# A vision tower's middle norm and FFN: two stages become one, with alternating units

## The edit

Middle norm and FFN become one stage without a block boundary. The order of the FFN's units changes: two hidden tiles alternate over one token block, then over the next, so that the first two units need only the first four tiles of tokens. The norm of token block 0 stands ahead of the units, that of blocks 1 to 3 between the instructions of units 0 to 5 (three windows of two units). Old h is turned by products of `hhi` and `hlo` with an fp32r identity, both added in the same PSUM bank; GpSimd's sums fall away, and so do the second copies of the turned tiles (`turned`). `pg` and `pu` have one PSUM bank each in place of two, `po` two in place of four; the weights have three slots, w_down two. The mixer's block loads the first FFN weights. The loop is unrolled; w_down's products are given out as two tiles of 128 tokens in each unit.

```diff
--- before.py
+++ after.py
@@ -781,6 +781,11 @@
                         sp.wait_ge(s["wohi"], 2 * pair + 2)
                         sp.wait_ge(s["wolo"], 2 * pair + 2)
                         load_wo(pair + 1)
+            sp.wait_ge(s["whi"], NJ)
+            sp.wait_ge(s["wlo"], NJ)
+            sp.wait_ge(s["par"], NJ)
+            sp.dma_start(wst[:, 0:2 * E], d["w_ffn"][0]).then_inc(s["w"], 16)
+            sp.wait_ge(s["w"], 16 * NJ)
 
...
-def phase_norm(nc, d, g):
+def phase_norm_ffn(nc, d, g, out):
...
+        PAIR = 2 * NT
+        PAIRS = NM // 2
+        WSLOTS = 3
+        whi = sb("f_whi", [P, WSLOTS, 2 * E], F32R)
+        wlo = sb("f_wlo", [P, WSLOTS, 2 * E], F32R)
+        wohi = [two(g.w2hi[:, 0:2 * E]), sb("f_wohi1", [P, 2, E], F32R)]
+        wolo = [two(g.w2lo[:, 0:2 * E]), sb("f_wolo1", [P, 2, E], F32R)]
+        ys = [sb(f"f_ys{i}", [P, 4, TBW], F32R) for i in range(2)]
+        identr = sb("nm_ident", [P, P], F32R)
+        pg = bank("f_pg")
+        pu = bank("f_pu")
+        po = [bank(f"f_po{i}") for i in range(2)]
+        ph = [bank(f"nm_h{i}") for i in range(2)]
+        pt = [ctx.enter_context(nc.psum_tensor(f"nm_t{i}", [P, KE, P], F32)) for i in range(2)]
+        pv = po[0][:, 0:2 * TT].rearrange("p (t n) -> p t n", n=2)
+        WINDOWS = NT - 1
...
+        def unit(k):
+
+            return k // PAIR * 2 + k % 2, k % PAIR // 2
+
+        def there(k):
+            return 0 <= k < FUNITS
+
+        def products(k):
+
+            odd, first = (k - 2, 2) if k % 2 else (k - 1, 0)
+            if not there(odd):
+                return []
+            return [(odd, CP * (odd // 2) + m, CP * unit(odd)[1] + m, m) for m in (first, first + 1)]
...
+        @block.gpsimd
+        def _(pool):
+            def split_w(m):
+                pool.wait_ge(s["whi"], m + 1)
+                nc.gpsimd.tensor_tensor(wlo[:, m % WSLOTS], wst, whi[:, m % WSLOTS].bitcast(F32), ALU.subtract).then_inc(s["wlo"], 1)
+
+            for m in range(NM):
+                split_w(m)
+
+        @block.tensor
+        def _(pe):
+            def project(k, part, out):
+                m, tb = unit(k)
+                return split_matmuls(nc, out, whi, wlo, g, lambda x, c: x[:, m % WSLOTS, E * part + P * c:E * part + P * (c + 1)],
+                                     lambda h, c: h[:, c, TBW * tb:TBW * tb + TBW])
+
+            def old(n):
+
+                if n >= TT:
+                    return
+                wait(pe, s["x"], n - 1)
+                for c in range(KE):
+                    for half in (g.hhi, g.hlo):
+                        mm = nc.tensor.matmul(ph[n % 2][:, P * c:P * c + P], tile(half, n)[:, c, :], identr[:],
+                                              start=half is g.hhi, stop=half is g.hlo)
+                mm.then_inc(s["H"], 1)
+
+            def back(n):
+
+                pe.wait_ge(s["n"], n + 1)
+                wait(pe, s["lo"], n - 1)
+                for c in range(KE):
+                    mm = nc.tensor.transpose(pt[n % 2][:, c, :], g.acc[:, n, P * c:P * c + P], g.ident[:])
+                mm.then_inc(s["B"], 1)
+
+            pe.wait_ge(s["one"], 1)
+            for n in range(TT):
+                mm = nc.tensor.matmul(pv[:, n, :], g.sqa[:].rearrange("p t n -> p (t n)")[:, P * n:P * n + P], ones[:],
+                                      start=True, stop=True)
+            mm.then_inc(s["pv"], 1)
+            pe.wait_ge(s["identr"], 1)
+            for n in range(6):
+                old(n)
+            for n in range(3):
+                back(n)
+            old(6)
+            back(3)
+            old(7)
+            for k in range(FUNITS + 2):
+                n = CP * (k // 2) + CP
+                in_window = k < 2 * WINDOWS
+                if there(k):
+                    m, tb = unit(k)
+                    if k < 2 * NT:
+                        pe.wait_ge(s["lo"], CP * tb + CP)
+                    if k % PAIR < 2:
+                        pe.wait_ge(s["whi"], m + 1)
+                        pe.wait_ge(s["wlo"], m + 1)
+                    wait(pe, s["sg"], k)
+                    project(k, 0, pg[:]).then_inc(s["Ag"], 1)
+                    if in_window and k % 2 == 0:
+                        back(n)
+                        back(n + 1)
+                    if in_window and k % 2 == 1:
+                        back(n + 3)
+                        old(n + 6)
+                        old(n + 7)
+                    wait(pe, s["y"], k)
+                    project(k, 1, pu[:]).then_inc(s["Au"], 1)
+                    if in_window and k % 2 == 0:
+                        old(n + 4)
+                        old(n + 5)
+                        back(n + 2)
+                for odd, at, n, m in products(k):
+                    pair = odd // PAIR
+                    pe.wait_ge(s["yhi"], odd + 1)
+                    pe.wait_ge(s["ylo"], odd + 1)
+                    pe.wait_ge(s["wohi"], pair * 2 + 2)
+                    pe.wait_ge(s["wolo"], pair * 2 + 2)
+                    wait(pe, s["acc"], at - 1)
+                    cols = slice(P * m, P * m + P)
+                    for e in range(2):
+                        for a, b in ((0, wohi), (1, wohi), (0, wolo)):
+                            mm = nc.tensor.matmul(po[m % 2][:], ys[a][:, (odd - 1 + e) % 4, cols], b[pair % 2][:, e, :],
+                                                  start=(e == 0 and a == 0 and b is wohi), stop=(e == 1 and b is wolo))
+                    mm.then_inc(s["po"], 1)
+
...
+            def take_root(x, tb):
+                act.wait_ge(x.s_var, tb + 1)
+                nc.scalar.activation(x.root[:, at_of(tb)], x.var[:, at_of(tb)], ACT.Sqrt).then_inc(x.s_root, 1)
+
+            def scaled(x, n, signal):
+                act.wait_ge(x.s_rs, n // CP + 1)
+                nc.scalar.activation(g.acc[:, n, :], g.acc[:, n, :], ACT.Identity, bias=x.mrs[:, n:n + 1],
+                                     scale=x.rs[:, n:n + 1]).then_inc(s[signal], 1)
+
+            def new(n):
+
+                act.wait_ge(s["B"], n + 1)
+                nc.scalar.activation(tile(g.hhi, n), pt[n % 2][:], ACT.Copy).then_inc(s["hi"], 1)
+
+            def gate(k):
+                act.wait_ge(s["Ag"], k + 1)
+                wait(act, s["y"], k - 1)
+                nc.scalar.activation(sg[:, k % 2, :], pg[:], ACT.Silu).then_inc(s["sg"], 1)
+
+            def round_y(k):
+                act.wait_ge(s["y"], k + 1)
+                wait(act, s["po"], CP * ((k - 4) // 2 + 1))
+                nc.scalar.activation(ys[0][:, k % 4], y[:, k % 2], ACT.Copy).then_inc(s["yhi"], 1)
+
+            nc.scalar.activation(identr[:], g.ident[:], ACT.Copy).then_inc(s["identr"], 1)
+            split_w(0)
+            act.wait_ge(s["rms"], 1)
+            nc.scalar.activation(rroot[:], rvar[:], ACT.Sqrt).then_inc(s["rroot"], 1)
+            take_root(mid, 0)
+            for n in (0, 1):
+                scaled(mid, n, "n")
+            new(0)
+            scaled(mid, 2, "n")
+            new(1)
+            scaled(mid, 3, "n")
+            split_w(1)
+            new(2)
+            new(3)
+            for k in range(FUNITS):
+                window = k // 2 + 1
+                n = CP * window
+                if k < 2 * WINDOWS and k % 2 == 0:
+                    take_root(mid, window)
+                    scaled(mid, n, "n")
+                    scaled(mid, n + 1, "n")
+                if k < 2 * WINDOWS and k % 2 == 1:
+                    new(n + 2)
+                for tb in range(NT):
+                    if complete(k - 1) == tb:
+                        take_root(last, tb)
+                    if complete(k - 2) == tb:
+                        for t in tiles_of(tb):
+                            scaled(last, t, "n_act")
+                gate(k)
+                if k < 2 * WINDOWS and k % 2 == 0:
+                    new(n)
+                    scaled(mid, n + 2, "n")
+                    new(n + 1)
+                    scaled(mid, n + 3, "n")
+                if k < 2 * WINDOWS and k % 2 == 1:
+                    new(n + 3)
+                if k % PAIR < 2:
+                    pair, e = k // PAIR, k % PAIR
+                    act.wait_ge(s["wo"], pair * 16 + 16)
+                    wait(act, s["po"], PAIR * 2 * (pair - 1))
+                    nc.scalar.activation(wohi[pair % 2][:, e], wost[:, e], ACT.Copy).then_inc(s["wohi"], 1)
+                if split_at(k) < NM:
+                    wait(act, s["Au"], k)
+                    split_w(split_at(k))
+                round_y(k)
+            take_root(last, NT - 2)
+            for t in tiles_of(NT - 2):
+                scaled(last, t, "n_act")
+            take_root(last, NT - 1)
+            for t in tiles_of(NT - 1):
+                if t not in ON_VECTOR:
+                    scaled(last, t, "n_act")
...
+            def residual(n):
+
+                dve.wait_ge(s["H"], n + 1)
```

(244 more changed lines are left out.)

119 lines of the change are left out of this document (removed).

## The program it belongs to

```python
h = tok(x, ...)                                  # (2048 tokens, 512)
# attn = the mixer: y (2048, 4096), gated; its own RMS norm at the end:
yf = y * silu(gate)
yn = norm_w * (yf * rsqrt(mean(yf * yf) + EPS))
attn = yn @ W_out.T                              # (2048, 512)
h = layernorm(h + attn)                          # the middle norm
gated = silu(h @ w_gate.T) * (h @ w_up.T)        # hidden width 2048
h = layernorm(h + gated @ w_down.T)
```

## Where the time went without the edit

| | us |
|---|---|
| time, median of 3 runs | 2015.32 (2013.34 to 2017.77) |
| the profiled execution's own time | 2014.05 |
| its span | 2012.3 |
| TensorE busy with products | 1875.0 (93%) |
| TensorE loading weights | 1513.9 (75%) |
| VectorE busy | 1376.3 (68%) |
| ScalarE busy | 688.4 (34%) |
| GpSimd busy | 562.5 (28%) |

### One profiled run, no edit

The page is one execution under the profiler, slowest core; times in us unless marked ns, Lnnn a source line. Parts: engine busy times, 40 slices in busy tenths (PEclk is TensorE's granted clock), DMA queues, the critical chain, the costliest instruction groups (busy, mean ns, idle before and its releaser), DMA issues. The chain is left out here.

```text
span 2012.3 us, 34408 instructions
## 1 busy us (share of the span) xinstructions
PE 1875.0 (93%) x12980; PEld 1513.9 (75%) x12980; DVE 1376.3 (68%) x2185; ACT 688.4 (34%) x1119; POOL 562.5 (28%) x394
## 2 busy tenths in 40 slices
PE   0687999999999999999999999999689999999997
PEld 0455778887887888788788878877568888888885
DVE  8856888788888888888888888787733333333336
ACT  1755433333333333333343333333331112111214
POOL 5751332332233233233332332332510000000000
PEclk9998999999999999999999999999789999999999
DMA  1612111111111111111211211200010001000102
GB/s 42 138 45 81 53 52 48 49 55 48 50 51 52 50 50 43 60 50 39 64 50 38 65 50 38 60 32 17 11 51 13 21 31 31 21 21 21 31 1 84
DMA packets 51999, 90.85 MB, mean 45 GB/s; under 512 B 15760, under 2 KB 16656, under 8 KB 51728
## 3 DMA queue, kind: packets, MB, share of 16 engines
q1 hardware_dynamic: 51856, 88.90, 14.4%
HBM read 74.72 MB, written 5.77 MB: 40 GB/s over the span
## 5 line engine op out<-in xcount | busy, mean ns | idle before, releaser
L918 POOL TENSOR_TENSOR M<-Z,G 128x512 f32<-128x512 f32 x128 | 164.5, 1285 | 815.9 <-DVE Z L858 815.9
L873 DVE SCALAR_TENSOR_TENSOR cv<-ph,par_j,cv 128x506 f32<-128x506 f32 (+2 forms) x384 | 285.4, 743 | 15.1 <-ACT cv L805 6.0
L420 PE MATMUL pg<-hhi,whi 128*128 128x512 f32 x512 | 212.8, 416 | 0.0
L420 PE MATMUL ph<-hhi,whi 128*128 128x512 f32 x512 | 201.1, 393 | 5.6 <-DVE wlo L836 3.7
L1326 DVE TENSOR_TENSOR f_y<-f_sg,f_pu 128x512 f32<-128x512 f32 x64 | 44.0, 688 | 233.5 <-PE f_pu L420 229.0
L420 PE MATMUL pg<-hhi,wlo 128*128 128x512 f32 x512 | 201.3, 393 | 0.0
L420 PE MATMUL ph<-hhi,wlo 128*128 128x512 f32 x512 | 200.6, 392 | 0.0
L420 PE MATMUL ph<-hlo,whi 128*128 128x512 f32 x512 | 200.1, 391 | 0.0
L420 PE MATMUL pg<-hlo,whi 128*128 128x512 f32 x512 | 199.8, 390 | 0.0
L805 ACT ACTIVATE cv<-ph,par_j 128x512 f32<-128x512 f32 x128 | 99.7, 779 | 254.7 <-PE ph L420 254.7
L823 ACT ACTIVATE hs<-cv 128x512 f32<-128x512 f32 x128 | 80.8, 631 | 281.2 <-DVE cv L873 281.2
(11 more groups left out here) (220 smaller groups left out, 3965.2 us busy)
## 6 DMA issues: line engine op xcount, KB each, us to landing
dec<-decay SPq DMA_DIRECT2D x256, 128.0 KB, 2.9
stage<-in_w_mix SPq DMA_DIRECT2D x32, 516.0 KB, 4.2
Vs<-V SPq DMA_DIRECT2D x64, 128.0 KB, 2.3
wost<-in_w_out SPq DMA_DIRECT2D x16, 512.0 KB, 3.7
stage<-in_w_ffn SPq DMA_DIRECT2D x16, 512.0 KB, 3.4
f_wost<-in_w_down SPq DMA_DIRECT2D x8, 512.0 KB, 3.5
out<-acc SPq DMA_DIRECT2D x3, 1024.0 KB, 4.2
x<-in_x SPq DMA_DIRECT2D x1, 1024.0 KB, 4.9
```

Of the source, the lines that this page charges most:

```text
L420: mm = nc.tensor.matmul(out, w_of(w, k), h_of(h, k), start=(k == 0 and n == 0), stop=(k == KE - 1 and n == 2))
L873: stt(cv[:, :, late:], projected[:, :, 0:H - late], par[:, j % 4, tap:tap + 1], cv[:, :, late:], ALU.mult, ALU.add).then_inc(s["conv"], 1)
L918: tt(M[:], Z[:], g.G[:, CP * tb:CP * tb + CP, :].unsqueeze(1).to_broadcast([P, 2, CP, CHUNK]), ALU.mult).then_inc(s["M"], 1)
```

## Forecast, written ahead of the run

A chain through VectorE and ScalarE bounds the gap before the FFN, then TensorE sets the end. -34 + 15 + 8 - 4 = -15 us, perhaps some more: 1998 us, 8 times in 10 between 1985 and 2010.

## On the chip

Run time stayed within half a per cent, down by 0.40%.

Five runs took 2007.21 us in the median (2003.9 to 2007.88), five of the kernel before 2014.11 us (2011.07 to 2017.77). The ratio is 0.9960, with a 95% interval of 0.9947 to 0.9973: faster by 0.4%, where 0.86% was forecast. The profiled execution has a span of 2004.9 us, 7.4 us less than that of before (2012.3).

A forecast was written before the change was run, and what follows sets the result against it.

The forecast's parts named there:

- The early start: FFN unit 0, behind the mixer, needs only tiles 0 to 3: starts at about 1438 us, 34 us earlier.
- The turning in the windows: Between the first six units TensorE turns 12 new tiles (48 transposes) and 8 old (64 products): some 15 us.
- The waits: In each of three windows, VectorE's 15 to 18 us of work against TensorE's 16 to 20: about 8 us.
- The clock: At the FFN's start, the lower clock is left sooner: perhaps some more gain beyond -15 us, no size given.
- The strongest way to be slower: Waits between first units keep TensorE at the lower clock: 43 us of products take 87, ends about 2040 us; slower 0.06.
- The end: At the loop's end, where TensorE has 6.08 us of work in 10, unrolling wins 4 us.

## Afterwards

### Why the prediction was right or wrong

The direction was right, and 2007.21 us lies in the range of 1985 to 2010 us, but near its upper end: the time fell by 6.9 us in the medians, less than half of the 17 us forecast. The sum was -34 (earlier start) + 15 (turning between the units) + 8 (waits) - 4 (end) = -15 us, with some more from the clock. Read from the traces in the same order it is -30.2 + 12.7 + 8.8 - 5.2, with 4.7 us more for the lower clock and 1.7 us of small steps: -7.5 us, against -7.4 between the spans.

**The main cause.** The FFN starts 30.2 us sooner (1441.44 against 1471.64 us), but its first six units, with the norm between them, take 73.9 us where their products need 43.5; only about 5 us at the end come on top. That the windows (three stretches of two units, with the norm of one token block in each) hand the start back was tested directly: with the norm of all blocks ahead of unit 0, and all else as changed, unit 0 started 33.6 us later and the kernel took only 4.3 us more (2011.51 us). So the interleaving earns about 4 us of its 33.6. What takes the rest is TensorE's own turning work (12.7 us), its waits (8.8 us) and the lower clock (7.2 us, of which the old kernel lost 2.5 too). The rest of the FFN keeps its pace of 0.2265 us per product.

**The early start, forecast at 34 us: 30.2 us.** The start was put at 1438 us and came at 1441.44. The sum counted four residuals (old h added to the scaled `acc`, with statistics) at VectorE's 0.74 and 0.69 us each, 1.43 us. They came every 1.71 us, the time of eight identity products of 0.213 us; TensorE was granted the lower clock (0.50) from 1420 to 1441 us. That is about 1 us in all. The rest is mainly 1.6 us between the mixer's last product (1414.47 us) and the first of the row sums (1416.05 us), which the sum left out, and the mixer's end, 0.6 us later in this execution. Removing GpSimd's sums did speed VectorE's small steps: 0.17 us against 1.18 us. Putting them back slowed two of these steps to 1.27 and 1.18 us again. The Trainium skill's page "SBUF — State Buffer", section "Who interferes with whom", says that a VectorE instruction with two inputs in SBUF contends with a GpSimd instruction that reads SBUF, and that `tensor_scalar` can contend in its 2-port modes; the trace agrees: one of the two slow steps has two inputs in SBUF, the other is a `tensor_scalar`, and both overlap GpSimd's sums (1421.05 to 1423.53 us). In which mode the second ran, no run shows.

**The turning in the windows, forecast at 15 us: 12.7 us.** 7.1 us for old h (0.111 us per product, where 0.1 had been put without a row for it) and 5.6 us for the new tiles (0.12 us per transpose on average, where 0.2 had been put). The size was about right; it is the largest single part given back. Part of it is the identity form itself: with GpSimd's sums and four transposes per tile, turning old h took 3.6 us and units 0 to 5 took 3.9 us less, at the price of the slow steps at the start.

**The waits, forecast at 8 us from VectorE's load: 8.8 us.** The size was right by luck, since the reason was not. VectorE was put at 15 to 18 us of work in each window; it was busy for 36.6 us in the 73.9 us of all three, about 12 in each. A step that was ready (the low part of a window's last tile) stood in its program behind one that waited for TensorE. Moving one low part and one residual ahead of the gate product, with the same work, took 4.6 us off the six units and brought the kernel to 2001.61 us. About half of that is waits (6.6 us in place of 8.8); the other half is time at the lower clock: the first projection of unit 2 takes 2.88 us there in place of 4.60. What remained are waits for the normalized tiles, 6.6 us; that the chain through statistics, scales and ScalarE sets them is read from the trace and was not tested.

**The clock, forecast as a small gain: a loss of 7.2 us, 2.5 of them the old kernel's too.** This is the term with the wrong sign. The forecast expected that an earlier start would leave the lower level sooner. It did not: the first projection took 5.38 us, as in the old kernel (5.33 us). And TensorE's idle times of 1.6 to 3.2 us brought the lower clock back in units 2 and 4: projections that take 2.88 us at full clock took 4.15 to 4.60 us. With its idle time in these units filled by products whose results are dropped, the clock stayed at 1.00 there, and the six units took 70.6 us, 3.3 us less. The kernel's own time shows this only weakly: 2004.61 us, 1 to 2.6 us less than the change, with intervals that overlap. The strongest way to be slower that was named, the lower clock through all three windows, came true in parts: the clock was at full in 1450 to 1460 us and between the waits. The Trainium skill's page "TensorE: Matmul & The Clock Gate", section "What's actually happening", has two levels of the array's clock, set by how busy it was of late; the rows show these two, 0.50 and 1.00.

**The end, forecast at 4 us from the unrolled loop: 5.2 us, for another reason.** Before, the last unit's low part was made at 1994.63 us, 7 us after its gate product, behind sums and statistics in VectorE's program, and TensorE waited 4.3 us for it. Moving that step alone in the old kernel, with its loop kept, removed the wait (0.5 us left) and took 2.8 us off the time. The other 2 to 3 us were not isolated. The trace shows two candidates: the last gate product comes 2.9 us behind the start of the last projection in place of 4.9, where ScalarE had normalized four tiles ahead of it, and fewer products and sums are left behind it (36 products in place of 48). That the size came out near 4 is luck.

What stays open: the parts were taken out one at a time (4.6, 3.9 and 3.3 us of 30.4), not together. They overlap, since in each of the three runs the time at the lower clock fell too (from 7.2 to 5.2, 4.2 and 2.3 us); what all three give together is not known.

### What to carry to other kernels

When a stage is interleaved with the one that follows it, count what moves onto the busy engine and what each engine's program order makes it wait for: here 30 us of earlier start turned into 5 us or less, and moving two steps of VectorE by a few lines gained nearly as much again as the whole change. A step that is ready should not stand behind one that waits for the engine it is meant to feed; look for idle time on an engine ahead of an instruction while a later one of its program has its inputs. Short waits of TensorE cost more than their length when the products behind them run at the lower clock: here that followed waits of 1.6 to 3.2 us, and not those of 0.63 us.

### What was not expected of the hardware

- From one start to the next, an fp32r product of 128 columns takes 0.213 us at the lower clock and 0.11 us at full, half of what 512 columns take (0.427 and 0.227 us) and not a quarter.
- The granted clock stayed at 0.50 from 1420 to 1430 us although the profile counts TensorE busy for all of it, with 48 such short products and their weight loads; with the whole norm ahead of the FFN it stayed at 0.50 up to 1475 us, and rose only in the 512-wide products that followed. Mixed with 512-wide products, the same short ones ran at 1.00 (1450 to 1460 us).
